# Last turn, gate logits and sigmoids moved into the expert block; first batch routed on three groups' scores; rows fetched in ascending order

## Chip, cores and metric

The kernel runs on 1 core of one Trainium2 chip. The time is the device time of one execution in microseconds (us). The granted TensorE clock is given as a share of full speed (1.00 is 2.4 GHz, 0.50 is 1.2 GHz).

## What is computed

Six sublayers on x of shape [2, 1024, 256] (2048 tokens of 256 numbers), each followed by a layer norm: a Hyena convolution, a cross attention, a slot mixer, a chunked self attention, a second cross attention, and a mixture of experts. The change touches the last two. Cut to them, the reference reads:

```python
w = softmax(Q @ K.T * scale + bias)                 # second cross attention
x = layernorm(x + w @ V)
scores = sigmoid(xf @ gate_weight.T)                # T = 2048 tokens, 32 experts
sfc = scores + e_score_correction_bias
masked = sfc where its group of 4 is among the 4 best of 8 groups, else 0
topk_idx = top_k(masked, 6)
tw = 2.5 * scores[topk_idx] / sum(scores[topk_idx])
routed = sum over experts e of combine[:, e] * (silu(xf @ gate_e.T) * (xf @ up_e.T)) @ down_e.T
shared = (silu(xf @ sg.T) * (xf @ su.T)) @ sd.T     # two shared experts of width 128
x = layernorm(x + routed + shared)
```

All data are fp32; only masks and counts of tokens are bf16.

## The kernel before

**Tiling.** The 2048 tokens are 16 tiles of 128 tokens (i), 8 units of two tiles (u), 4 groups of four tiles (g). `m.X` holds the tokens by rows, `m.XT` the same turned (features by tokens). A stage is a block: every engine runs its own written-out list of instructions and all meet at a barrier before the next block.

**Second cross attention** (`cross_attend`, layer 1). For each group TensorE (PE) transposes the weights and multiplies them by the values (`attend`), VectorE (DVE) adds and takes the layer norm's statistics (`norm_sum`, `norm_scale`, `norm_first` for the first tile of a unit), ScalarE (ACT) takes the roots and normalises the unit's second tile (`norm_root`, `norm_second`). PE then turns the unit (`norm_turn`, 4 transposes, L331), ACT copies it to `m.XT` (`norm_copy`, L337), and PE computes the gate's logits of a group (`gate_logits`, 16 records of 32 columns, L1851). After all four groups, ACT takes one sigmoid over all tiles (L1167), and the block ends.

**Expert block** (`experts`). Tokens are sorted by expert with DMAs through HBM buffers, in two batches: batch 0 is tiles 0 to 4, batch 1 tiles 5 to 15. Its steps:
- DVE routes a batch (`route`): it ends with the mask of the six experts of each token (L2235). PE counts and prefixes the mask (`positions`, `positions_late`), DVE makes row numbers (`places`, `places_late`) and the table of which expert owns each row tile (`own_tiles`, `own_offsets`; for the second batch `order_late`, `own_tiles_late` and PE's `owners_late`). In a token's list of six rows, k = 0 is the highest row number and k = 5 the lowest.
- Beside that, PE runs the shared experts: eight `gate_up` (each 8 records of 512 columns, L1998) and four `down` (16 records, L2009). ACT takes a Silu for each, DVE a product (`multiply_shared`, L2317). A `gate_up(n)` waits for the product n-2, a `down(q)` for the product 2q+1; DVE runs routing and products in one fixed order.
- GpSimd (POOL) spreads rows: 30 scatters for batch 0, then 66 for batch 1 (L1949). The SP queue fetches sorted tiles of 128 rows (L1934), the first one after all 30 scatters have landed.
- The loop runs over 158 row tiles (61 of batch 0, 97 of batch 1). Per tile PE turns the rows (L2079), multiplies by gate and up (L2094), turns the hidden rows (L2101), multiplies by down (L2107); ACT copies and applies Silu, DVE multiplies and copies, ACT stores the tile to HBM (L2172).
- POOL gathers each token's six output rows back (`bring_back`, L1957, 96 gathers, ring of 12 buffers), after `tiles_left(until)` has seen the stores of the tiles that can hold the row. For the last batch all six gathers of tile i wait for `until(i - 5)` = 61 + 6 (i - 4) + 31 tiles: 152 for i = 14, all 158 for i = 15. DVE adds each, times its share, to `m.X` (`take`, L2385). `due(j)` says how many takes DVE does in iteration j of the loop, 10 or more tiles after the stores that they wait for.
- After the loop: the remaining takes, the statistics, ACT's roots and normalisation (`normalise`: L2188 first tile, L315 second tile), and five output DMAs (L1942).

## Time and profile before

| | |
|---|---|
| median of 3 runs | 943.52 us (941.2 to 943.87) |
| the profiled execution: device time | 940.12 us |
| its span, first to last instruction | 938.3 us |
| PE matmul busy | 754.8 us, 80% |
| DVE busy | 640.4 us, 68% |
| ACT busy | 378.1 us, 40% |
| POOL busy | 313.0 us, 33% |
| mean granted clock | 0.914 |

The expert loop alone is over a quarter of the span. In the page's list of groups the loop's lines stand first: L2094, L2107 and L2079 for PE, L1949 and L1957 for POOL. The busy shares are means over stages with different limits; the chain of waits and the timeline say which engine ends last in each. A timeline row is: start, duration, engine, line, operation, output<-inputs, shape, count, and in brackets the idle time before it and what ended it. One fp32 matmul is two records, a transpose is one.

### The profile page before, as it was taken

How to read it: one execution, taken by the hardware profiler on the slowest of the kernel's cores; microseconds unless marked ns; L12 is line 12 of the kernel's file. 1: busy time of each engine (PE TensorE's matmuls, PEld its weight loads, DVE VectorE, ACT ScalarE, POOL GpSimd, SP SyncE). 2: the span in 40 equal slices, each digit the busy share in tenths (PEclk: the TensorE clock that was granted, in tenths of full speed). 3: DMA queues.
4: the chain of work that ended last, by engine and by line, in shares of the span. 5: the costliest groups of instructions: out<-in, count | busy, mean ns of one | idle time of the engine just before them, and what ended most of it. 6: DMA issues, size and time to landing. Idle time of an engine off the chain costs nothing. (4 is left out here: it accounts for less than half of the span.)

```text
span 938.3 us, 11922 instructions
## 1 busy us (share of the span) xinstructions
PE 754.8 (80%) x3176; PEld 514.0 (55%) x3176; DVE 640.4 (68%) x1506; ACT 378.1 (40%) x870; POOL 313.0 (33%) x276
## 2 busy tenths in 40 slices
PE   6695869933993687785599687898999999999990
PEld 2343424411441475563355465646888888888880
DVE  4969579899989768483759858555753335646565
ACT  4464340212011255522401243412566666666665
POOL 0620003100311400030015710067777747145664
PEclk9798889975998899797989899799999999999995
DMA  8000000000020105100099709422888768778875
GB/s 295 0 1 0 17 0 0 1 0 0 0 65 25 35 19 178 51 1 0 1 310 410 282 13 398 170 74 102 252 262 265 241 190 262 204 216 244 241 217 179
DMA packets 79001, 122.49 MB, mean 131 GB/s; under 512 B 13112, under 2 KB 63352, under 8 KB 77658
## 3 DMA queue, kind: packets, MB, share of 16 engines
q1 hardware_dynamic: 46450, 75.40, 24.1%
q0 software_dynamic: 9216, 25.18, 8.7%
q10 hardware_dynamic: 23272, 21.15, 6.5%
q8 instruction: 30, 0.49, 0.2%
q14 instruction: 33, 0.27, 0.1%
HBM read 64.81 MB, written 56.89 MB: 130 GB/s over the span
## 5 line engine op out<-in xcount | busy, mean ns | idle before, releaser
L2094 PE MATMUL PS<-EW,ex_xgT 128*128 x632 | 162.7, 380 | 0.3 <-ACT ex_xgT L2154 0.3
L1949 POOL DMA_INDIRECT sorted<-X,ex_row x96 | 99.0, 1031 | 80.0 <-DVE ex_row L2249 51.1
L2371 DVE TENSOR_TENSOR IV<-IV,PS 128x128 f32<-128x128 f32 x158 | 45.4, 287 | 111.6 <-ACT IV L2160 109.2
L2094 PEld LDWEIGHTS PS<-EW,ex_xgT 128*128 128x128 f32 x632 | 107.7, 190 | 8.8 <-issue 0.5
L2107 PE MATMUL PS<-EW,IV 128*128 x316 | 94.0, 380 | 0.3 <-DVE IV L2377 0.3
L2154 ACT ACTIVATE ex_xgT<-PS 128x256 f32<-128x256 f32 x158 | 60.7, 384 | 71.7 <-ACT zeros L2166 68.9
L1957 POOL DMA_INDIRECT IV<-sorted,ex_row x64 | 62.2, 972 | 49.6 <-issue 23.7
L2166 ACT ACTIVATE zeros<-PS 128x256 f32<-128x256 f32 x158 | 60.7, 384 | 24.9 <-PE PS L2107 24.1
L2107 PEld LDWEIGHTS PS<-EW,IV 128*128 128x128 f32 x316 | 59.8, 190 | 8.9 <-issue 0.8
L2079 PE MATMUL PS<-ident,ex_xg 128*128 128x128 f32 x316 | 60.4, 273 | 0.7 <-DMA ex_xg<-sorted 0.6
L437 POOL TENSOR_TENSOR X<-cv_sums 128x1024 f32<-128x1024 f32 x4 | 9.4, 2360 | 142.1 <-PE PS L757 127.3
L2079 PEld LDWEIGHTS PS<-ident,ex_xg 128*128 128x128 f32 x316 | 44.4, 141 | 17.0 <-issue 0.9
L2377 DVE COPY IV<-PS 128x128 f32<-128x128 f32 x158 | 45.4, 288 | 11.3 <-PE PS L2101 10.6
L331 PE MATMUL PS<-ident,X 128*128 128x128 f32 x160 | 24.8, 287 | 30.4 <-DVE X L309 18.9
L661 DVE SCALAR_TENSOR_TENSOR pj_taps<-pj_padded,cols,pj_taps 128x2048 f32<-128x2048 f32 x12 | 40.5, 3378 | 8.4 <-ACT pj_taps L641 8.2
L809 ACT ACTIVATE cv_z<-PS 128x512 f32<-128x512 f32 x16 | 8.7, 594 | 92.3 <-PE PS L757 88.0
L561 PE MATMUL PS<-XT,pj_w 128*128 128x512 f32 x96 | 45.3, 626 | 0.0
L2160 ACT ACTIVATE IV<-PS 128x128 f32<-128x128 f32 x158 | 43.8, 277 | 3.3 <-PE PS L2094 3.3
L249 PE MATMUL PS<-FW,ident 128*128 128x512 f32 x12 | 11.3, 1094 | 41.1 <-DVE cv_sums L450 24.2
L2101 PE MATMUL PS<-ident,IV 128*128 128x128 f32 x158 | 43.1, 273 | 0.0
L1957 POOL DMA_INDIRECT FW<-sorted,ex_row x32 | 31.3, 977 | 30.2 <-DMA sorted<-zeros 22.3
L285 DVE TENSOR_TENSOR X<-PS,X 128x512 f32<-128x512 f32 x40 | 27.2, 680 | 19.8 <-PE PS L1765 8.2
(413 smaller groups left out, 1627.6 us busy)
## 6 DMA issues: line engine op xcount, KB each, us to landing
ex_xg<-sorted SPq DMA_DIRECT2D x158, 128.0 KB
sorted<-zeros ACTq DMA_DIRECT2D x158, 128.0 KB
sorted<-zeros SPq DMA_DIRECT2D x1, 12800.0 KB, 54.5
EW<-in_experts SPq DMA_DIRECT2D x8, 1536.0 KB, 22.0
sorted<-zeros SPq DMA_DIRECT2D x1, 8192.0 KB, 27.0
XT<-in_xT SPq DMA_DIRECT2D x4, 512.0 KB, 8.4
X<-in_x SPq DMA_DIRECT2D x4, 512.0 KB, 5.5
FW<-in_forward SPq DMA_DIRECT2D x1, 1536.0 KB, 12.3
```

Of the source, the lines that this page charges most:

```text
L561: ins = t.matmul(m.PS[:, n % 4, :], W[:, k, c * P:(c + 1) * P], m.XT[:, k, g * BANK:(g + 1) * BANK], start=k == 0, stop=k == KD - 1)
L1949: pool.indirect_dma_start(m.sorted[b][:, :], bass.IndirectOffsetOnAxis(ap=row[:, i, k:k + 1], axis=0), m.X[:, i, :], None).then_inc(spread ...
L1957: pool.indirect_dma_start(yg(n), None, m.sorted[b][:, :], bass.IndirectOffsetOnAxis(ap=row[:, i, k:k + 1], axis=0)).then_inc(fetched[n % G ...
L2079: ins = t.transpose(m.PS[:, XB + j % 2, k * P:(k + 1) * P], XG[:, j % RING, k * P:(k + 1) * P], m.ident[:, :])
L2094: ins = t.matmul(m.PS[:, GB + j % 2, 0:D], XGT[:, j % 2, k, :], weights_of(j, k * D), start=k == 0, stop=k == KD - 1)
L2101: t.transpose(m.PS[:, TB + j % 2, 0:P], HG[:, j % 2, :], m.ident[:, :]).then_inc(h_turned, 1)
L2107: t.matmul(m.PS[:, DB + j % 2, 0:D], HGT[:, j % 2, :], weights_of(j, 2 * D), start=True, stop=True).then_inc(downed, 1)
L2154: a.activation(XGT[:, j % 2, :, :], m.PS[:, j % 2, 0:KD * P].rearrange("p (k t) -> p k t", k=KD), ACT.Copy).then_inc(x_ready, 1)
L2160: a.activation(SG[:, j % 2, :], m.PS[:, 2 + j % 2, 0:P], ACT.Silu).then_inc(silued, 1)
L2166: a.activation(Y[:, j % STORES, :], m.PS[:, 6 + j % 2, 0:D], ACT.Copy).then_inc(y_ready, 1)
L2371: v.tensor_tensor(HG[:, j % 2, :], SG[:, j % 2, :], m.PS[:, 2 + j % 2, P:2 * P], ALU.mult).then_inc(h_ready, 1)
L2377: v.tensor_copy(HGT[:, j % 2, :], m.PS[:, 4 + j % 2, 0:P]).then_inc(hT_ready, 1)
```

## The change

- **Cross attention, layer 1**: `gate_logits(g - 2)` now comes ahead of `norm_turn` of group g - 1, and into PSUM bank 1. The last two units (6 and 7, tiles 12 to 15) are not turned there, the fourth group's logits are not computed there, and the sigmoid is gone. PE ends with two warm-up matmuls of 512 columns whose output is unused.
- **Expert block, start**: PE first turns units 6 and 7, then `gate_up(0)`, then the fourth group's logits. ACT takes a sigmoid over the first three groups (12 tiles), copies the two turned units, makes the three bf16 constants, takes the sigmoid of the fourth group. DVE routes batch 0 after the first sigmoid.
- **Shared experts beside the second routing**: the mask comes ahead of `multiply_shared(4)`; `positions_late` moves from behind `down(1)` to behind `gate_up(4)`; `order_late` comes ahead of `multiply_shared(5)`; `multiply_shared(6)` moves into `places_late`; `own_tiles_late` comes ahead of `multiply_shared(7)`; `owners_late` ahead of `down(3)`.
- **Gathers of batch 1**: a token tile's six rows are fetched with k = 5 first and k = 0 last, and each waits for its own number of tiles, `until_pair` = 61 + 6 (i - 4) + 31 - k. `due` follows: every take of batch 1 comes 5 iterations earlier.
- **After the loop**: statistics of tile 14 ahead of the last six takes; scales of units 0 to 6 before them; between the last takes DVE normalises the first tiles of units 0 to 3, which ACT did before; the output DMAs wait on the new counters. ACT takes seven roots at once instead of six, and the seventh unit's root no longer stands behind twelve normalisations.

Two declarations of semaphores are left out below.

```diff
@@ -1135,14 +1135,16 @@
                         attend(g)
-                    if 1 <= g <= GROUPS:
-                        for u in (2 * g - 2, 2 * g - 1):
-                            norm_turn(t, m, s, u, turn_banks)
-                    if layer and g >= 2:
+                    if layer and 2 <= g <= GROUPS:
                         t.wait_ge(m.gate_loaded, 16)
...
                         t.wait_ge(s.xt_done, 2 * g - 2)
-                        gate_logits(t, m, g - 2, 0)
+                        gate_logits(t, m, g - 2, 1)
+                    if 1 <= g <= GROUPS - layer:
+                        for u in (2 * g - 2, 2 * g - 1):
+                            norm_turn(t, m, s, u, turn_banks)
+                if layer:
+                    warm_up(t, m, 2, W[:, 0:4, :])
@@ -1154,7 +1156,7 @@
                         a.activation(WT[:, g % 2, :], m.PS[:, 2, :], ACT.Identity).then_inc(wcopied, 1)
-                    if g >= 2:
+                    if 2 <= g <= GROUPS + 1 - layer:
                         for u in (2 * g - 4, 2 * g - 3):
@@ -1162,10 +1164,6 @@
                             norm_second(a, m, s, u)
-                if layer:
-                    a.wait_ge(m.logits, GROUPS)
-                    a.activation(m.score[:, :, :], m.PS[:, 0, :].rearrange("p (i e) -> p i e", i=TILES),
-                                 ACT.Sigmoid).then_inc(m.scored, 1)
@@ -1871,10 +1869,10 @@
     LATE_TILES = TILES - SPLIT
-    until = lambda n: FIRST[LAST] + TOP_E * (n + 1) + EXPERTS - 1
+    until_pair = lambda n: FIRST[LAST] + TOP_E * (pairs[n][1] - SPLIT + 1) + EXPERTS - 1 - pairs[n][2]
     batch_of = lambda j: max(b for b in range(LAST + 1) if FIRST[b] <= j)
     pairs = [(b, i, k) for b, (lo, hi) in enumerate(BATCHES[:-1]) for k in range(TOP_E) for i in range(lo, hi)]
-    pairs += [(LAST, i, k) for i in range(*BATCHES[LAST]) for k in range(TOP_E)]
+    pairs += [(LAST, i, k) for i in range(*BATCHES[LAST]) for k in reversed(range(TOP_E))]
     pairs_until = lambda b: TOP_E * BATCHES[b][1]
@@ -1937,8 +1937,11 @@
                     fetch(j)
-                for lo, hi in ((0, 2), (2, 4), (4, 6), (6, 7), (7, 8)):
-                    wait_normed(sp, s, hi)
+                for lo, hi, firsts, halves in ((0, 2, 2, 0), (2, 4, 4, 0), (4, 6, 4, 2), (6, 7, 4, 3), (7, 8, 5, 3)):
+                    sp.wait_ge(s.normed_first, firsts)
+                    sp.wait_ge(s.normed_second, hi)
+                    if halves:
+                        sp.wait_ge(normed_half, halves)
                     sp.dma_start(out[:, 2 * lo:2 * hi, :], m.X[:, 2 * lo:2 * hi, :]).then_inc(stored, 16)
@@ -1981,10 +1984,9 @@
                     bring_back(n)
-                for i in range(LATE_TILES):
-                    tiles_left(until(i))
-                    for k in range(TOP_E):
-                        bring_back(pairs_until(0) + TOP_E * i + k)
+                for n in range(pairs_until(0), len(pairs)):
+                    tiles_left(until_pair(n))
+                    bring_back(n)
@@ -2048,25 +2050,34 @@
+                for u in last_units:
+                    turned = m.PS[:, 4 + u % 2, :].rearrange("p (k i t) -> p k i t", k=KD, i=2)
+                    for k in range(KD):
+                        for i in range(2):
+                            ins = t.transpose(turned[:, k, i, :], m.X[:, 2 * u + i, k * P:(k + 1) * P], m.ident[:, :])
+                    ins.then_inc(rows_turned, 1)
                 t.wait_ge(m.shared_loaded, 16)
                 gate_up(0, 0, 0)
+                t.wait_ge(columns_set, 2)
+                gate_logits(t, m, GROUPS - 1, 1)
                 t.wait_ge(narrowed, 3)
...
                 positions()
+                t.wait_ge(m.scored, 2)
                 gate_up(1, 0, 1)
...
                 gate_up(4, 2, 0)
+                positions_late()
                 gate_up(5, 2, 1)
                 down(1)
-                positions_late()
                 gate_up(6, 3, 0)
...
                 down(2)
+                owners_late()
                 down(3)
-                owners_late()
@@ -2135,9 +2146,20 @@
+                def scores(lo, hi):
+                    a.wait_ge(m.logits, hi)
+                    a.activation(m.score[:, 4 * lo:4 * hi, :], m.PS[:, 1, 4 * lo * EXPERTS:4 * hi * EXPERTS].rearrange("p (i e) -> p i e", e=EXPERTS),
+                                 ACT.Sigmoid).then_inc(m.scored, 1)
+
+                scores(0, GROUPS - 1)
+                for n, u in enumerate(last_units):
+                    a.wait_ge(rows_turned, n + 1)
+                    a.activation(m.XT[:, :, 2 * u * P:(2 * u + 2) * P], m.PS[:, 4 + u % 2, :].rearrange("p (k t) -> p k t", k=KD),
+                                 ACT.Identity).then_inc(columns_set, 1)
                 a.wait_ge(m.dispatch_loaded, 16)
...
                     a.activation(dst[:, :], src_, ACT.Copy).then_inc(narrowed, 1)
+                scores(GROUPS - 1, GROUPS)
                 for q in range(GROUPS):
@@ -2182,19 +2204,18 @@
                 def normalise(u):
-                    if u < UNITS - 1:
+                    if 4 <= u < UNITS - 1:
                         a.wait_ge(s.scaled, u + 1)
                         x = m.X[:, 2 * u, :]
-                        a.activation(x, x, ACT.Identity, bias=s.shift[:, u, 0:1], scale=s.rstd[:, u, 0:1]).then_inc(s.normed_first, 1)
+                        a.activation(x, x, ACT.Identity, bias=s.shift[:, u, 0:1], scale=s.rstd[:, u, 0:1]).then_inc(normed_half, 1)
                     norm_second(a, m, s, u)
-                for u in range(UNITS - 2):
+                for u in range(UNITS - 1):
                     norm_root(a, m, s, u)
-                for u in range(UNITS - 2):
+                for u in range(UNITS - 1):
                     normalise(u)
-                for u in (UNITS - 2, UNITS - 1):
-                    norm_root(a, m, s, u)
-                    normalise(u)
+                norm_root(a, m, s, UNITS - 1)
+                normalise(UNITS - 1)
@@ -2230,9 +2251,9 @@
                     dve.wait()
+                    v.tensor_tensor(MASK[:, of, :], rest[:, of, 0:EXPERTS], masked[:, of, 0:EXPERTS], ALU.not_equal).then_inc(masks, 1)
                     if late:
                         multiply_shared(4)
-                    v.tensor_tensor(MASK[:, of, :], rest[:, of, 0:EXPERTS], masked[:, of, 0:EXPERTS], ALU.not_equal).then_inc(masks, 1)
@@ -2287,7 +2308,7 @@
-                def places_late():
+                def places_late(between):
@@ -2298,6 +2319,7 @@
                     dve.chain(v.scalar_tensor_tensor(in_new, flat(slot), 0.0, in_new, ALU.is_ge, ALU.mult))
+                    between()
                     dve.chain(v.tensor_tensor(in_new, in_new, flat(opened[:, 0:N, :]), ALU.add))
@@ -2355,13 +2377,13 @@
                 multiply_shared(1)
+                v.wait_ge(m.scored, 2)
                 route(SPLIT, TILES)
+                order_late()
                 multiply_shared(5)
-                order_late()
-                multiply_shared(6)
-                places_late()
+                places_late(lambda: multiply_shared(6))
+                own_tiles_late()
                 multiply_shared(7)
-                own_tiles_late()
                 own_offsets(1, 0)
@@ -2380,15 +2402,17 @@
                     v.wait_ge(fetched[n % GATHERS], nth(n, GATHERS))
-                    if k:
-                        v.wait_ge(taken, n if b == LAST else n - (BATCHES[b][1] - BATCHES[b][0]) + 1)
+                    if b == LAST and k < TOP_E - 1:
+                        v.wait_ge(taken, n)
+                    elif b < LAST and k:
+                        v.wait_ge(taken, n - (BATCHES[b][1] - BATCHES[b][0]) + 1)
                     v.scalar_tensor_tensor(m.X[:, i, :], yg(n), share[:, i, k:k + 1], m.X[:, i, :],
...
                     early = min(pairs_until(0), max(0, (j - FIRST[LAST] - LAG) * 4 // 3))
-                    return early + sum(until(n // TOP_E) + LAG + n % TOP_E <= j for n in range(len(pairs) - pairs_until(0)))
+                    return early + sum(until_pair(n) + LAG <= j for n in range(pairs_until(0), len(pairs)))
@@ -2413,13 +2437,22 @@
+                def last_stats(i):
+                    dve.chain(v.bn_stats(s.st[:, (UNITS - 1) % 2, i, :], m.X[:, 2 * (UNITS - 1) + i, :]))
+                    v.bn_aggr(s.mv[:, UNITS - 1, i, :], s.st[:, (UNITS - 1) % 2, i, :]).then_inc(s.stats, 1)
+
                 finish_takes(done, pairs_until_unit(UNITS - 2))
...
                     norm_sum(v, dve, m, s, u, None)
+                finish_takes(max(done, pairs_until_unit(UNITS - 2)), len(pairs) - TOP_E)
+                last_stats(0)
                 for u in range(UNITS - 1):
                     norm_scale(v, dve, s, u)
-                finish_takes(pairs_until_unit(UNITS - 2), len(pairs))
-                norm_sum(v, dve, m, s, UNITS - 1, None)
+                for u in range(4):
+                    take(len(pairs) - TOP_E + u)
+                    norm_first(v, m, s, u)
+                finish_takes(len(pairs) - TOP_E + 4, len(pairs))
+                last_stats(1)
                 norm_scale(v, dve, s, UNITS - 1)
...
```

## Rows read from the trace of the kernel before

**Rows 1.** The chain of waits that ended last (start, us, what), 610 to 660 us

```profile
614.89 1.20 POOL sorted L1949
...
653.15 2.42 DMA sorted<-X,ex_row
```

**Rows 2.** Timeline, second cross attention: start, us, engine, line, operation [idle before <-releaser]

```profile
568.72 1.94 PE L249 MATMUL PS<-XT,ident 128*128 128x512 f32 x4
...
592.42 1.87 PE L1851 MATMUL PS<-gate,XT 128*128 128x32 f32 x16
...
596.06 1.17 PE L331 MATMUL PS<-ident,X 128*128 128x128 f32 x8 [1.77 <-DVE X L309]
...
597.02 6.88 PE L1851 MATMUL PS<-gate,XT 128*128 128x32 f32 x32
597.88 1.28 ACT L1167 ACT_TABLE_LOAD   x1
603.93 0.60 ACT L1167 ACTIVATE score<-PS 128x512 f32<-128x512 f32 x1 [4.77 <-PE PS L1851]
```

**Rows 3.** Timeline, start of the expert block, first batch's routing

```profile
604.90 6.51 PE L1998 MATMUL PS<-XT,EW 128*128 128x512 f32 x8 [1.00 <-PEq L1064]
...
609.89 0.33 DVE L2235 TENSOR_TENSOR ex_mask<-IV 128x160 bf16<-128x160 f32 x1
...
611.33 0.28 PE L2019 MATMUL PS<-ones,ex_mask 128*32 128x1 bf16 x5
```

**Rows 4.** Busy time by stretch: PE, PEld, DVE, ACT, POOL, then granted clock, DMA share, GB/s

```profile
597.00:604.00 7.00, 6.90 (x34) 6.76 (x32) 0.00 (x0) 2.21 (x4) 0.00 (x0) 0.50 0.02 6
604.00:611.00 7.00, 6.10 (x8) 2.52 (x8) 4.77 (x41) 2.36 (x5) 0.00 (x0) 0.53 0.00 0
652.00:657.00 5.00, 5.00 (x18) 3.78 (x16) 0.48 (x1) 0.67 (x2) 3.78 (x5) 0.70 0.35 119
660.00:680.00 20.00, 20.00 (x113) 17.49 (x112) 16.58 (x39) 11.97 (x37) 16.04 (x14) 1.00 0.80 249
```

**Rows 5.** Timeline, end of the shared expert and the loop's first transposes

```profile
638.67 0.09 DVE L2279 MEMSET IV<- 128x32 f32 x1 [3.24 <-PE PS L2043]
...
645.29 3.62 PE L2009 MATMUL PS<-EW,FW 128*128 128x256 f32 x16
...
651.48 5.41 PE L2009 MATMUL PS<-EW,FW 128*128 128x256 f32 x16 [2.57 <-DVE FW L2317]
...
657.85 0.94 PE L2079 MATMUL PS<-ident,ex_xg 128*128 128x128 f32 x4 [0.65 <-DMA ex_xg<-sorted]
```

**Rows 6.** Timeline after the loop: last stores, gathers, accumulation, layer norm

```profile
909.92 0.33 ACTq L2172 DMA_DIRECT2D sorted<-zeros  x1
...
912.94 1.20 POOL L1957 DMA_INDIRECT FW<-sorted,ex_row  x1 [0.80 <-DMA sorted<-zeros]
...
917.11 0.33 ACTq L2172 DMA_DIRECT2D sorted<-zeros  x1
...
918.87 1.21 ACT L296 ACTIVATE ln_std<-ln_mv,eps 128x2 f32<-128x2 f32 x6
...
920.92 0.94 POOL L1957 DMA_INDIRECT IV<-sorted,ex_row  x1 [0.38 <-issue]
...
926.19 0.17 DVE L301 RECIPROCAL ln_rstd<-ln_std 128x2 f32<-128x2 f32 x1 [5.30 <-ACT ln_std L296]
...
927.17 1.19 POOL L1957 DMA_INDIRECT IV<-sorted,ex_row  x1 [0.30 <-DVE X L2385]
928.84 4.41 DVE L2385 SCALAR_TENSOR_TENSOR X<-IV,ex_share,X 128x256 f32<-128x256 f32 x8
933.28 0.75 DVE L288 BATCH_NORM_STATS2 ln_st<-X 128x6 f32<-128x256 f32 x2
...
935.08 0.41 DVE L309 TENSOR_SCALAR X<-X,ln_rstd,ln_shift 128x256 f32<-128x256 f32 x1
```

**Rows 7.** DMA issues from 900 us: operation, engine, count, median us from issue to landing

```profile
IV<-sorted,ex_row POOLq DMA_INDIRECT x16, 3.3
```

More of the change, by code:

```diff
@@ L1910, in experts @@
         gu_done, silu_done, prod_done, down_done, added = (sem(f"shared_{n}") for n in ("gu", "silu", "prod", "down", "added"))
+        rows_turned, columns_set = sem("rows_turned"), sem("columns_set")
+        last_units = (UNITS - 2, UNITS - 1)
         step, stored, narrowed, shares_set = sem("step"), sem("stored"), sem("narrowed"), sem("shares_set")
@@ L1917, in experts @@
         fetched = [sem(f"fetched{r}") for r in range(GATHERS)]
-        taken, based = sem("taken"), sem("based")
+        taken, based, normed_half = sem("taken"), sem("based"), sem("normed_half")
         x_turned, x_ready, gated, silued, h_ready, h_turned, hT_ready, downed, y_ready = (sem(f"tile_{n}") for n in (
```

## The prediction

> **What bounds the kernel now.** I read the chain of waits first. Its loop part is TensorE (PE) alone, tile after tile: between 660 and 680 us PE is busy 20.00 of 20.00 us [rows 4]. So the loop's rate stands still under this change, which alters nothing that PE does per tile, and the time can change at two places only: when the loop starts, and what follows its end.
>
> *Start.* The chain ahead of the loop is POOL's 30 scatters of batch 0: the first starts at 614.89, the last one's data is waited for from 653.15 [rows 1], and PE's first transposes follow at 657.85, released by a DMA [rows 5]. The first scatter in turn waits for the routing, and that for the block's start (604.90), for DVE's mask (ready at 609.89 + 0.33 = 610.22) and for PE, which comes to the count only at 611.33, behind a `gate_up` of 6.51 us [rows 3]. Ahead of that lies the end of the cross attention: PE computes the last two groups' logits from 597.02 for 6.88 us, then a sigmoid of 0.60 at 603.93 [rows 2]. PE has half its clock there: 0.50 granted from 597 to 604 and 0.53 from 604 to 611 [rows 4]. It fell after a gap of 1.77 us in PE's work [rows 2].
>
> *End.* After the last store (917.11) ACT takes six roots (918.87), then twelve normalisations, and only then the seventh unit's root, for which DVE sits idle 5.30 us until 926.19. Twelve takes follow (the last eight 4.41 us from 928.84), statistics at 933.28, and the last normalisation at 935.08; the span ends at 938.3 [rows 6]. POOL's last gather starts at 927.17, and gathers land 3.3 us later in the median [rows 6, 7], about 930.5, when DVE still has five takes to do (4.41 / 8 = 0.55 each). DVE is the bound of the end, POOL close behind.
>
> **The cross attention's end and the block's start.** All in the time of the profiled execution.
> - The third group's turn and the second group's logits swap places: 1.87 for the logits [rows 2] and about the same 1.17 as the last turn for the other, 594.3 as before. The copies behind them end about 595.0.
> - The third group's logits follow at once: 1.87 us at full clock, half of what the 6.88 us row held. Ends 596.9.
> - Two warm-ups: 1.94, what an equal pair takes at 568.72 [rows 2]. 598.8. ACT and DVE are through by 596.6 (their last normalisations end before the 597.88 table load and are not moved).
> - Barrier: the old sigmoid ends at 604.53, PE starts at 604.90 [rows 2, 3]: 0.37. The expert block starts at 599.1, 5.8 us earlier.
> - New on the path is the sigmoid's table load: in the trace it lay under PE's logits (1.28 at 597.88, with 4.77 us of idle time behind it [rows 2]); now nothing covers it. 1.28 + 0.50 for 384 columns (512 took 0.60): scores at 600.9.
> - The mask took 610.22 - 604.90 = 5.3 us from the block's start; the same now from the scores: 606.2. It could be 0.2 less, since the memsets ahead are now covered.
> - PE must be free then. It has the two turns (1.17 [rows 2]), one `gate_up` (eight records of 512 columns, four of which take 1.94 with their run-in: 3.5 to 3.9) and 1.87 of logits: 6.5 to 6.9 us, ready at 605.6 to 606.0, just ahead of the mask. I take 606.3 for both together.
> - The count starts at 606.3 instead of 611.33: **5.0 us gained** for the first scatter, and so for all 30, whose pace does not change. If PE's clock is low through these steps, `gate_up` costs 6.51 and the logits 3.4 as seen in [rows 2, 3], and the gain shrinks to between 0 and 3.
>
> At this place a rule of the Trainium skill speaks against the change. The trace shows 1.28 us for a table load, and ACT goes on after it: 597.88 + 1.28 = 599.16, with nothing of ACT's due. The page "ScalarE: Activation LUTs", section "What ACT_TABLE_LOAD costs", adds a drain of about 1.38 us to each switch between sets. By that page, as an estimate, the gain here would be 3.6 instead of 5.0 and the forecast 1.4 us later; the trace does not bear it out where ACT is busy, because the roots start at 918.87, within 1.8 us of the last store at 917.11, with a table load between them [rows 6].
>
> **The shared experts beside the second routing.** Their end must not become the new bound. Before, PE starts the last `down` 2.57 us late, waiting for a product, and it takes 5.41 instead of 3.62 us [rows 5] since the clock had fallen (0.70 over 652 to 657 [rows 4]). Both go: DVE's 3.24 us wait before `order_late` [rows 5] goes because the count comes one `gate_up` and one `down` earlier, so DVE has finished row numbers and the product for the last `down` sooner. Shared work then ends about 2.57 + 1.8 - 1 (the added waits for `added`) = 3.4 us earlier than now relative to the block, say 4 us ahead of the first fetched tile. The second batch's list is needed when the 30 scatters are done and comes earlier than before. So the bound stays POOL's scatters and the start gains the whole 5.0.
>
> But PE then sits idle for about 4 us ahead of the loop, where it sat 0.65 before [rows 5]. Gaps of 1.77 and 2.57 us were each followed by half clock [rows 2, 4, 5], so I expect the loop's first tiles at half clock. Price: the `down` that ran through such a spell lost 5.41 - 3.62 = 1.8 us [rows 5]; the spell here falls partly on the start-up, where PE waits anyway, or lasts somewhat longer. I take **2.0 us lost**, between 0 and 3.5. The Trainium skill ("TensorE: Matmul & The Clock Gate", "HAM oscillation — how this bites in real kernels") states the same danger, that a wait of PE between two bursts makes the next one start cold; without it, the sum would be 2.0 lower.
>
> **In the loop** nothing is on the path: batch 1's takes come 5 tiles earlier, and so do their gathers' waits. A gather now waits per tile: one per tile time of the loop (657.85 to 917.11 over 158 tiles is 1.64 us with run-in and run-out [rows 5, 6], so about 1.63), against POOL's pace of 0.94 + 0.30. Five waits instead of one added 0.08 us where they were already met (idle 0.38 against 0.30 [rows 6]).
>
> **The end.** DVE, from its own rows:
> - The four takes right behind the loop (0.59 each) move into it; five takes of tile 14 (2.9) and its statistics (half of 0.75, plus the aggregation, 0.55) come ahead of the scales. DVE was free at 926.19 - 5.30 = 920.9, of which the scales of six units took about 1.8, waiting for the roots. So its takes and statistics end at 918.8 - 2.3 + 3.5 = 920.0, when the roots (918.87 + 1.21 [rows 6], one more: 0.2) are nearly all there.
> - Seven scales of about 0.3: 922.0. Four takes with four normalisations (0.59 + 0.41 [rows 6]): 926.0. Two takes: 927.2. Statistics of one tile: 0.55, to 927.7.
> - From the aggregated statistics to the span's end it was 938.3 - (933.28 + 1.05) = 4.0. Ends at 931.7: **6.6 us gained**.
> - Next in line: the last gather. A store's landing let POOL go 3.0 us after its issue (909.92 to 912.94 [rows 6]); 917.11 + 3.0 + 0.4, landed 3.3 later [rows 7]: 923.8, 2.8 us before its take. ACT: 7 roots, 10 normalisations of 0.49 from 920.3, then 925.2, ahead of the last root. Output: three of the five transfers start close together behind the fourth DVE normalisation (926.0); if they were to hold the last one up it costs up to 1.5. I take 0.1 off for it: **6.5**.
>
> **Sum.** Span 938.3 - 5.0 + 2.0 - 6.5 = 928.8. The profiled execution lay at 940.12, 1.8 above its span, so 930.6; the median of the runs shown, 943.52, is 3.4 above the profiled one, so **934.0 us** as a median, 9.5 us or 1.0% faster.
>
> **Rivals.**
> - *Low clock in the head too.* [...] Warm-ups and `gate_up` cost up to double: 2 to 4 us of the 5.0 go. For it: the same engine history up to 594. Against: the gap is closed and two full-width matmuls stand behind. Time 936.8. Chance 0.25.
> - *The end is bound by gathers or outputs.* Stores that take 5 us to land instead of 3.0, and the outputs behind one another: 2 to 3 us of the 6.5 go. Time 936.5. Chance 0.15.
> - *The head does not do what it says*: PE's shared work or the first fetch ends when it ends now, because `order_late` ahead of a product holds the next `gate_up`. The loop starts as before, only the end gains: 938.3 - 6.5 + 5.2 = 937.0. Chance 0.07.
> - *No fall before the loop.* Then 934.0 - 2.0 = 932.0. Chance 0.10.
> - *The table load costs more than its row.* The rows leave room for 918.87 - 917.11 - 0.33 - 1.28 = 0.15 us beside it where ACT is busy [rows 6]; if at the block's start it took as much again as its own 1.28, the head gains 3.7 and the time is 935.3. Chance 0.03. The Trainium skill's drain, above, is such a cost.
> - *Slower: POOL falls behind in the loop.* Each of batch 1's 66 gathers now has four more waits. If gather plus waits takes more than a tile's 1.63 us, POOL slips each time, takes wait for it, and with them the products that feed PE. At 2.0 us it is 66 * 0.37 = 24 us, less some 7 us of slack (takes are due 10 tiles or 16 us after the stores; landing 5, gather 1 and its landing 3 are taken off): +17 on 934, 951. It decides from 0.38 us of extra waits per gather; the trace shows 0.08. Chance 0.05.
>
> **How the numbers follow.** Likeliest: head 5.0, 2.0 lost, end 6.5, with 0.35 of the chance, 934.0. 0.3% is 2.8 us, about what a measurement of this kernel can tell from no change: 940.7 to 946.3 is "same". All cases but the last lie below 940.7; with something for what I have not seen, faster 0.90, same 0.05, slower 0.05. The range must hold the bounds of the head (0 to 5.2), the low clock (0 to 3.5) and the end (4 to 7): 930.0 to 939.0.
>
> **What would show it.** Right: the first scatter near 609.9 (against 614.89); the loop's first transposes near 652.9, with a granted clock of 0.5 around it; the idle time before L301 for the last unit gone, the last gather near 921 to 922, the last statistics near 927.5 less the loop's 3.0. Wrong, if the clock at 597 to 604 is 0.50 (head), if PE's last shared `down` ends later than the first fetch (then the order beside the second routing costs), or if DVE's takes in the loop wait for DMA and PE shows idle time there.

## The result, and the profile after

The changed kernel takes 932.32 us (median of 7 runs, 928.58 to 937.32), the kernel before, on the same chip, 942.09 (7 runs, 940.08 to 943.87). The ratio is 0.9901 with a 95% interval of 0.9872 to 0.993: 9.8 us faster, where 9.5 had been worked out. The profiled execution took 933.86, its span is 932.1.

The page of the changed kernel: its span, the busy time of the engines, and the shares of the engines in the chain of waits:

```profile
span 932.1 us, 12038 instructions
PE 760.5 (82%) x3180; PEld 517.5 (56%) x3180; DVE 639.2 (69%) x1510; ACT 375.7 (40%) x867; POOL 315.1 (34%) x276
...
PE 28%; POOL 3%; issue 1%; DMA 1%; DVE 1%; ACT 0%; ACTq 0%; POOLq 0%; DVEq 0%
```

PE is still the loop's only bound and nothing of its work was taken out; what moved is at the loop's two ends.

**A yardstick inside the trace.** The two spans differ by 6.2 us only (938.3 and 932.1), less than the medians. They can't be compared directly: code that is the same in all kernels here ran at different paces in different executions. The last such instructions are the third group's weighted sums of values (L1123) in the second cross attention. The timeline has them in the kernel before, and then in the changed one, as

```profile
582.06 1.99 PE L1123 MATMUL PS<-x_val,x_wT 128*128 128x256 f32 x8 [0.69 <-ACT x_wT L1156]
```

```profile
586.86 1.99 PE L1123 MATMUL PS<-x_val,x_wT 128*128 128x256 f32 x8 [0.69 <-ACT x_wT L1158]
```

so 4.8 us later after the change, which has changed nothing up to there. Below, "behind the anchor" is the distance from this instruction's start in the same trace. From the anchor to the end of the span it was 356.2 us and is 345.2: 11.0 less. Of these, 4.1 lie ahead of the last store (335.0 to 330.9) and 6.9 behind it (21.2 to 14.3).

**The head.** Timeline of the changed kernel, end of the cross attention and start of the expert block, which answers to [rows 2, 3]:

```profile
598.02 2.38 PE L1849 MATMUL PS<-gate,XT 128*128 128x32 f32 x16 [0.83 <-ACT XT L337]
600.21 3.23 PE L249 MATMUL PS<-x_w,ident 128*128 128x512 f32 x4
603.82 1.28 ACT L2151 ACT_TABLE_LOAD   x1 [4.13 <-PEq L1064]
603.86 1.06 PE L2057 MATMUL PS<-ident,X 128*128 128x128 f32 x8 [0.42 <-PEq L1064]
604.76 3.60 PE L2000 MATMUL PS<-XT,EW 128*128 128x512 f32 x8
605.11 0.49 ACT L2151 ACTIVATE score<-PS 128x384 f32<-128x384 f32 x1
608.20 1.87 PE L1849 MATMUL PS<-gate,XT 128*128 128x32 f32 x16
610.48 0.32 DVE L2254 TENSOR_TENSOR ex_mask<-IV 128x160 bf16<-128x160 f32 x1
610.95 0.26 PE L2021 MATMUL PS<-ones,ex_mask 128*32 128x1 bf16 x5 [0.89 <-DVE ex_mask L2254]
...
614.49 1.20 POOL L1952 DMA_INDIRECT sorted<-X,ex_row  x1 [46.22 <-DVE ex_row L2270]
```

The expert block starts 17.0 us behind the anchor (603.86), against 22.8 before (604.90): 5.8 nearer. The first scatter is 27.6 behind it, against 32.8: 5.2 nearer. The 3.23 of the warm-ups was 1.94 in the plan: the clock had fallen.

Busy time and clock of the changed kernel by stretch (columns as in [rows 4]):

```profile
597.00:600.00 3.00, 2.17 (x18) 2.01 (x16) 2.42 (x11) 2.39 (x6) 0.00 (x0) 0.89 0.97 410
600.00:602.00 2.00, 2.00 (x4) 1.02 (x5) 0.00 (x0) 0.00 (x0) 0.00 (x0) 0.50 0.30 119
...
603.00:611.00 8.00, 6.69 (x36) 4.29 (x35) 4.78 (x41) 4.04 (x9) 0.00 (x0) 1.00 0.00 0
657.00:660.00 3.00, 2.45 (x7) 1.85 (x8) 0.00 (x0) 0.75 (x2) 2.39 (x3) 0.56 0.87 284
661.00:680.00 19.00, 19.00 (x108) 16.61 (x107) 16.00 (x38) 11.33 (x34) 15.04 (x14) 1.00 0.78 239
```

Half clock (0.50) falls on the warm-ups, full clock on `gate_up` behind them, and half clock returns at the loop's first tile.

**The start of the loop**, timeline, answering to [rows 5]:

```profile
650.99 3.69 PE L2011 MATMUL PS<-EW,FW 128*128 128x256 f32 x16 [0.47 <-ACT XT L2147]
657.36 1.07 PE L2090 MATMUL PS<-ident,ex_xg 128*128 128x128 f32 x4 [2.67 <-DMA ex_xg<-sorted]
658.62 2.07 PE L2105 MATMUL PS<-EW,ex_xgT 128*128 x4 [0.19 <-ACT ex_xgT L2176]
```

The last `down` is short again (3.69, was 5.41) and PE waits 2.67 us for the first tile. Its first gate-and-up group takes 2.07, where the kernel before, at full clock (1.00 over 658 to 661), has 1.13:

```profile
659.07 1.13 PE L2094 MATMUL PS<-EW,ex_xgT 128*128 x4 [0.28 <-ACT ex_xgT L2154]
```

**The end**, chain of waits of the changed kernel (start, us, what), answering to [rows 6]:

```profile
917.40 0.39 ACT zeros L2188
917.81 2.27 DMA sorted<-zeros
...
921.75 0.95 POOL IV L1960
922.69 0.30 issue
923.00 3.02 DMA IV<-sorted,ex_row
...
926.04 0.50 DVE X L2409
...
927.24 0.30 ACT ln_std L296
...
927.97 0.60 ACT X L315
```

Timeline of the same stretch:

```profile
919.57 1.40 ACT L296 ACTIVATE ln_std<-ln_mv,eps 128x2 f32<-128x2 f32 x7
...
923.00 1.04 POOL L1960 DMA_INDIRECT IV<-sorted,ex_row  x1 [0.30 <-issue]
...
925.27 0.47 DVE L2409 SCALAR_TENSOR_TENSOR X<-IV,ex_share,X 128x256 f32<-128x256 f32 x1
926.04 0.48 DVE L2409 SCALAR_TENSOR_TENSOR X<-IV,ex_share,X 128x256 f32<-128x256 f32 x1 [0.30 <-DMA IV<-sorted,ex_row]
```

The wait of 5.30 us for the seventh unit's root is gone: seven roots stand together. What ends last is now the last store, its landing (2.27), POOL's three last gathers at 1.25 us each and the landing of the last (3.02); DVE waits 0.30 us for it.

### The profile page after: what moved, and what is told of

Same layout as the page of the kernel before. It is cut to its first block and busy times, and to the rows that moved or that the text cites. A ratio compares the mean times of both kernels' runs of the same rounds, so it can differ in the third digit from the quotient of the medians.

```text
span 932.1 us, 12038 instructions
## 1 busy us (share of the span) xinstructions
PE 760.5 (82%) x3180; PEld 517.5 (56%) x3180; DVE 639.2 (69%) x1510; ACT 375.7 (40%) x867; POOL 315.1 (34%) x276
## 5 line engine op out<-in xcount | busy, mean ns | idle before, releaser
L2090 PEld LDWEIGHTS PS<-ident,ex_xg 128*128 128x128 f32 x316 | 44.8, 142 | 18.9 <-issue 3.2
L331 PE MATMUL PS<-ident,X 128*128 128x128 f32 x152 | 24.4, 294 | 23.8 <-DVE X L309 14.6
```

What stands on the lines that cost most here:

```text
L2090: ins = t.transpose(m.PS[:, XB + j % 2, k * P:(k + 1) * P], XG[:, j % RING, k * P:(k + 1) * P], m.ident[:, :])
```

## The experiments

"Ratio" is against the runs of the kernel before that were taken beside each kernel (medians 941.94 to 942.40 for the experiments), 95% interval in brackets. Distances are from the anchor of each kernel's own trace.

| kernel | median us (runs) | ratio | first scatter | last store | last store to end |
|---|---|---|---|---|---|
| before | 942.09 (7) | 1 | 32.8 | 335.0 | 21.2 |
| changed | 932.32 (7) | 0.9901 [0.9872, 0.993] | 27.6 | 330.9 | 14.3 |
| changed, once more | 934.52 (4) | 0.9915 [0.9898, 0.9933] | 27.4 | 332.4 | 15.1 |
| head_only | 941.66 (12) | 0.9993 [0.9976, 1.001] | 28.8 | 332.6 | 21.3 |
| end_only | 936.39 (6) | 0.9934 [0.9921, 0.9947] | 30.5 | 333.0 | 14.3 |
| order_only | 941.75 (12) | 0.9987 [0.9976, 0.9998] | 32.7 | 337.3 | 20.7 |
| norm_only | 939.74 (9) | 0.9969 [0.9955, 0.9982] | 32.6 | 335.7 | 18.9 |
| warm_loop | 931.80 (5) | 0.9892 [0.9874, 0.991] | 29.2 | 332.0 | 14.8 |
| no_warm_up | 929.07 (6) | 0.9866 [0.9845, 0.9887] | 26.3 | 330.5 | 14.6 |
| four_groups | 939.09 (12) | 0.9973 [0.9958, 0.9987] | 32.5 | 337.7 | 14.2 |
| table_twice | 933.81 (6) | 0.9908 [0.9887, 0.9928] | 29.0 | 332.9 | 14.2 |
| keep_busy | 931.21 (4) | 0.9878 [0.986, 0.9896] | 26.4 | 328.1 | 14.3 |
| head_no_warm_up | 939.63 (6) | 0.9971 [0.9955, 0.9987] | 26.3 | 330.1 | 21.3 |
| old_shared_order | 933.57 (5) | 0.9903 [0.9884, 0.9922] | 28.2 | 331.6 | 13.9 |

**head_only**: the cross attention, the scores and the order beside the second routing as changed; gathers, takes and layer norm as before.

> The parts of the change up to the loop alone (cross attention's end, sigmoids and last turn in the expert block, order beside the second routing); gathers, takes and layer norm as before. Yardstick inside a trace, because all that lies ahead of it is the same code and still differs by some us from one execution to the next: the start of the third group's weighting matmuls (L1123), 582.06 before and 586.86 after. From there it is 32.8 us to the first scatter before and 27.6 after. My theory (head and end gain separately): 27.6 here too, the last store 4.1 us nearer than before (335.05 to 331), the end as before, time 4.1 us less (ratio 0.996). Rival (the loop's start at half clock gives the gain back): first scatter 5 us nearer, last store unchanged, ratio 1.000.

By time it gives 0.7 us where I expected 4.1, and by its interval no more than 2.3; by its trace the first scatter is 4.0 us nearer and the last store 2.4. Alone, the head is not to be told from no change.

**end_only**: the other half of the diff, `until_pair`, `reversed(range(TOP_E))`, `due` and all that follows the loop.

> The parts from the gathers on alone: ascending order with a wait per row, takes 5 iterations earlier, roots, scales, normalisations and outputs in the new order; all ahead of the loop as before. Theory: from the last store to the span's end 14.3 us as after, where before took 21.2; time 6.9 us less, ratio 0.9927. Rival (the end gains only because the loop ends otherwise, or the waits per gather slow the loop): the store to end distance shrinks but the loop of 158 tiles takes longer than the 259.3 us from first transposes to last store, ratio above 0.996.

21.2 to 14.3 us behind the last store, and 6.2 us by time: the end as forecast. The whole change lies 2 to 3 us below it (0.9934 to 0.9901 and 0.9915): that is what the head adds, though the intervals overlap a little.

**order_only** and **norm_only** cut that half in two. The first has these lines and the waits, `bring_back` loop and `due` that follow from them:

```diff
-    until = lambda n: FIRST[LAST] + TOP_E * (n + 1) + EXPERTS - 1
+    until_pair = lambda n: FIRST[LAST] + TOP_E * (pairs[n][1] - SPLIT + 1) + EXPERTS - 1 - pairs[n][2]
-    pairs += [(LAST, i, k) for i in range(*BATCHES[LAST]) for k in range(TOP_E)]
+    pairs += [(LAST, i, k) for i in range(*BATCHES[LAST]) for k in reversed(range(TOP_E))]
```

and the second the rest of it (layer norm and output transfers), of which two places are shown:

```diff
-                for u in range(UNITS - 2):
+                for u in range(UNITS - 1):
                     norm_root(a, m, s, u)
...
+                for u in range(4):
+                    take(len(pairs) - TOP_E + u)
+                    norm_first(v, m, s, u)
```

> Of the end only the ascending gathers, their waits and the earlier takes; the layer norm in the old order. Theory: VectorE still waits for the seventh unit's root behind twelve normalisations of ScalarE and then has eleven takes to do, so only about one take is saved: last store to end 20.6 instead of 21.2, ratio 0.999 to 1.000. Rival (the gathers are what ended last, the order alone brings the gain): 15 to 17 us, ratio 0.994.

> Of the end only the new order of statistics, roots, scales and normalisations; gathers in bursts of six in the old order. Theory: VectorE is ready for the last takes early and then waits for GpSimd, whose last gather starts 10 us after the last store (927.17 against 917.11) and lands 3.3 later; from the last take on it is 6.1 us to the end, so 19.4 instead of 21.2, gain 1.8, ratio 0.998. Rival (the root behind the twelve normalisations was all there was): 15 us, ratio 0.993.

The first saves 0.5 us behind the last store, the second 2.3, both together 6.9. The traces show what is left in each. order_only, timeline: the rows come early and DVE still sits waiting for the root.

```profile
931.13 0.17 DVE L301 RECIPROCAL ln_rstd<-ln_std 128x2 f32<-128x2 f32 x1 [5.30 <-ACT ln_std L296]
```

norm_only, chain of waits: the root is early and POOL, with gathers still to issue behind the last stores, is late.

```profile
920.59 2.62 DMA sorted<-zeros
...
927.96 0.94 POOL IV L1960
...
929.21 1.02 POOL IV L1960
...
930.53 3.75 DMA IV<-sorted,ex_row
934.31 0.49 DVE X L2387
```

Its last gather starts 9.9 us behind the last store (920.6); in the changed kernel it is 5.2 (917.8, 923.0). Two serial chains ended close together, and cutting both gives more than the two cuts by themselves.

**warm_loop**: `warm_up(t, m, 2, m.EW[:, EXPERTS, 0:BANK], 3)` ahead of the loop, where PE idles.

> The changed kernel with three matmuls of 512 columns, output unused, between the shared experts' last product and the loop, where TensorE sits idle 2.67 us. Theory (the loop's first tiles lose about 1.2 us to the half clock that follows this gap: first transposes to the steady row of gates is 7.67 us against 6.57 before): granted clock 1.00 at the loop's start, that distance 6.6 again, time 1 to 1.5 us less than the changed kernel. Rival (the first tiles wait for fetched rows and for ScalarE anyway): distance unchanged within 0.3 us; or the matmuls end after the first rows arrive and cost what they overlap, up to 1 us.

The clock is 1.00 at the loop's start in its trace and the first group takes 1.13 instead of 2.07, but the time (0.9892 against 0.9901) doesn't tell it from the changed kernel: the 1 to 1.5 us that I expected were not seen.

**no_warm_up**:

```diff
-                if layer:
-                    warm_up(t, m, 2, W[:, 0:4, :])
```

> The changed kernel without the two warm-up matmuls at the end of the cross attention. Theory: in the profiled execution they ran at half clock (3.23 us instead of 1.94) and the clock came back only at their end; without them the expert block starts 3.2 us earlier, but the first shared gate_up (3.60) and the fourth group's logits (1.87) run at half clock (6.5 and 3.4) and TensorE comes to the count late, so that the first scatter is 0 to 2 us later. Rival (they only delay the barrier): first scatter 3 us earlier, time 3 us less.

My expectation of a later first scatter fell. The rival had the time right (3 us less) and the scatter only in its direction (1.3 us earlier, not 3): without the warm-ups the kernel is 3.3 us faster than with them (929.07 and 932.32). Against the changed kernel's second set of runs (after_again) the intervals are just apart (0.9887 and 0.9898), against its first set they overlap (0.9887 and 0.9872). The traces are clearer: in the three kernels without the warm-ups the first scatter is 26.3 to 26.4 us behind the anchor, in the six with them, four_groups left out, 27.4 to 29.2. Timeline and busy time of no_warm_up:

```profile
601.37 1.28 ACT L2149 ACT_TABLE_LOAD   x1 [1.15 <-PEq L1064]
603.15 5.36 PE L1998 MATMUL PS<-XT,EW 128*128 128x512 f32 x8
608.04 0.33 DVE L2252 TENSOR_TENSOR ex_mask<-IV 128x160 bf16<-128x160 f32 x1
608.35 1.87 PE L1847 MATMUL PS<-gate,XT 128*128 128x32 f32 x16
610.14 0.28 PE L2019 MATMUL PS<-ones,ex_mask 128*32 128x1 bf16 x5
```

```profile
600.00:606.00 6.00, 5.56 (x17) 3.89 (x17) 2.84 (x24) 3.38 (x8) 0.00 (x0) 0.50 0.16 66
```

The block starts 14.0 us behind the anchor (601.37 - 587.40) instead of 17.0. `gate_up` then does run at half clock (5.36 instead of 3.60), so PE reaches the count only at 610.14, 1.8 us after the mask, where the changed kernel has 0.15. 3.0 are gained and 1.6 given back: the count is 22.7 behind the anchor instead of 24.1. The warm-ups cost more than the slow `gate_up`, because the barrier ahead of the block waits for them and ACT and DVE wait with it, while the slow `gate_up` lies beside the sigmoid and the mask. These rows show 1.3 us; the medians show more (this profiled execution, 934.29, was the slowest of its six), and where the rest lies isn't seen.

**four_groups**: the first routing waits for all scores, `v.wait_ge(m.scored, 2)` ahead of `route(*BATCHES[0])`.

> The changed kernel, but VectorE routes the first batch only after the second sigmoid (all four groups), so one edit is undone: routing on three groups' scores. Theory (mask and count are on the path, TensorE is ready for the count at the same time as the mask): the mask starts at the second sigmoid's end, 4.8 us later, first scatter 4.7 later, of which the loop's start keeps 4 to 4.7 since all 30 scatters follow; time 4 to 5 us more, that is as slow at the loop's start as before. Rival (something else held the scatters): under 2 us.

The first scatter comes 4.9 to 5.1 us later, as expected, and the kernel is 4.6 to 6.8 us slower than the changed one. Where the first batch waits for all scores, the moved logits bring the first scatter next to nothing (32.5, before 32.8); routing it on three groups' scores is what the head lives on.

**table_twice**: `load_table(a, m, ACT.Sqrt)` ahead of `scores(0, GROUPS - 1)`.

> The changed kernel with one more table switch (a square root of 1 column) ahead of the first sigmoid, so that the block starts with two table loads instead of one. Theory (the load is on the path and costs its row): first scatter 1.28 + 0.1 to 0.2 us later, time 1.4 us more. By the Trainium skill, page ScalarE: Activation LUTs, section What ACT_TABLE_LOAD costs, a switch costs about 2.66 us with its drain: then 2.7 us. Rival (TensorE's count is what the scatter waits for, the mask has slack): under 0.7 us.

The edit was inert as a switch: the square root's table was still loaded from the attention, and the timeline has one activation of 0.20 more and the same single load:

```profile
604.72 0.20 ACT L263 ACTIVATE unread<-eps 128x1 f32<-128x1 f32 x1 [5.00 <-PEq L1064]
604.93 1.28 ACT L2151 ACT_TABLE_LOAD   x1
606.22 0.49 ACT L2151 ACTIVATE score<-PS 128x384 f32<-128x384 f32 x1
```

So it doesn't measure a second switch, and its time (0.9908) is the changed kernel's. But it and the changed kernel show ACT going on 0.01 us behind a load of 1.28 (604.93 + 1.28 = 606.21; 603.82 + 1.28 = 605.10).

**after_again** is the changed kernel once more.

> The changed kernel itself again, as the yardstick of this group on the same chip. Its seven runs so far lie between 928.58 and 937.32 us. Expected: median 931 to 934, ratio 0.990. If the seven were an unlucky draw (rival), 928 to 930, and then taking the warm-up matmuls out was worth nothing.

The median is 934.52, just above the 931 to 934 expected and away from the 928 to 930 of the rival: the first seven runs were not slow by chance.

**keep_busy**: no_warm_up with four matmuls of 512 columns ahead of the loop.

> The changed kernel without the two warm-up matmuls at the cross attention's end and with four matmuls of 512 columns, output unused, ahead of the loop. Theory: the first brings 3.3 us (929.07 against 932.32 so far), the second keeps the clock at 1.00 over the loop's first tiles and brings the 1.2 to 1.5 us that they lose; median about 927.5 to 928, ratio 0.985. Rival (the loop's start does not depend on the clock, or the four matmuls end after the first rows have arrived): 929 or more, ratio 0.9866 or above.

```profile
651.79 3.60 PE L249 MATMUL PS<-EW,ident 128*128 128x512 f32 x8
655.83 0.83 PE L2088 MATMUL PS<-ident,ex_xg 128*128 128x128 f32 x4 [0.44 <-DMA ex_xg<-sorted]
```

In its trace they fill PE's wait and the clock stays (1.00 over 656 to 660, against 0.50 in no_warm_up); its last store is 2.4 us nearer to the anchor than no_warm_up's. The medians don't confirm it: 0.9878 and 0.9866, with intervals that overlap, and 931.21 us lies in the rival's range (929 or more), not at the 927.5 to 928 expected. What the loop's start would give at full clock is between nothing and 2.4 us.

**head_no_warm_up**: head_only without the warm-ups.

> The parts up to the loop alone, without the warm-up matmuls. With them these parts gave 0.7 us (ratio 0.9993, 0.9976 to 1.001). Theory (the warm-ups at half clock cost 3 us of the 5 that the head was to bring): first scatter 36 us or less behind the first group's weighting matmuls, where before has 41.7 and the head with warm-ups 37.9; time 3.5 to 4 us less than before, ratio 0.996. Rival (the head brings nothing by itself, whatever is ahead of the barrier): ratio 0.999 to 1.000.

2.8 us by time (the interval excludes no change), short of the 3.5 to 4 expected, and 2.0 below head_only, whose interval it overlaps. The first scatter is 35.3 us behind the first group's weighted sums (614.37 - 579.09), as expected. By median and by trace the warm-ups cost in both pairs.

**old_shared_order**: the order beside the second routing as before, on DVE and PE.

> The changed kernel with the order beside the second routing undone: mask behind the product, late positions behind the second down, products ahead of order_late, places_late and own_tiles_late, owners_late last. Theory: TensorE's last shared down then ends 2 to 4 us later relative to the count (43.7 us now, 45.6 before), just about when the first rows arrive (46.4 us behind the count), so the loop starts 0 to 2 us later and has less of a gap before it; time +0 to +1.5 us. Rival (this order is what makes the head's gain count): the loop starts 3 us later or more, time +3.

Same time as the changed kernel (0.9903, 0.9901). The idle time and the half clock are back ahead of the last `down`, and it ends just as the first rows arrive:

```profile
654.05 5.41 PE L2011 MATMUL PS<-EW,FW 128*128 128x256 f32 x16 [2.65 <-DVE FW L2338]
...
659.70 0.66 PE L2090 MATMUL PS<-ident,ex_xg 128*128 128x128 f32 x4
660.75 1.13 PE L2105 MATMUL PS<-EW,ex_xgT 128*128 x4 [0.40 <-ACT ex_xgT L2176]
```

The loop's transposes come 47.5 us behind the count instead of 46.4, but the clock is full there and the first group takes 1.13. What the reordering gains in time it gives back in clock.

## Why the prediction held, point by point

- **The end**, 6.5 forecast, 6.9 measured from the last store. The total was right, its terms and its bound were not, and part of the agreement is luck. The last store stands at 917.81 here and at 917.11 in the working, so distances from it are compared. I had the last gather start 3.4 us behind it (920.5) and land 2.8 us before its take. POOL could start it only 5.2 us behind (923.0), since three gathers queue at 1.25 us each behind the store's landing, and the working had only one. It landed 8.2 us behind the store (926.02). DVE would have been ready for the last take at 7.9 (925.74) instead of 9.5 (926.6), as a take and a normalisation in turn took 0.72 us and not 1.00; it waited 0.30 us. The rest was longer than worked out: from the last statistics (their end, 927.20) to the span's end 4.9 us instead of 4.0, where 0.1 had been put for the output transfers. The other traces with the whole new end show that the bound changes from execution to execution. In after_again, warm_loop and no_warm_up the last take waits 1.8 to 2.2 us for its gather, and behind the statistics 4.0 to 4.1 us follow; in the other six it waits 0 to 0.3 us and 4.8 to 5.1 us follow. Last store to end is 13.9 to 15.1 in all nine. So the rival "bound by gathers or outputs" came true in small; no run tests the output transfers by themselves.
- **The head**, first scatter: 5.0 forecast; 5.2 in the profiled pair. That agreement is luck in part. Over the four traces with the old head it lies 32.2 us behind the anchor in the mean (30.5 to 32.8), over six with the new head and warm-ups 28.4 (27.4 to 29.2; four_groups is left out): 3.8. One term that failed is "Two warm-ups: 1.94", with the logits ahead of them at 1.87: they took 3.23 to 3.76 and, in five of the six, 1.94 to 2.75 (3.42 in warm_loop). That was the rival "low clock in the head too", as far as the barrier. Behind it the rival was wrong: the warm-ups brought the clock back, and `gate_up` took 3.60 to 3.62. The other term was put at nothing: "594.3 as before". PE's waits for DVE's normalisations at the turns of the second and third group (1.19 and 0.24 us) go, since the logits now stand ahead of the turns. Timeline before, then changed:

```profile
585.25 1.12 PE L331 MATMUL PS<-ident,X 128*128 128x128 f32 x8 [1.19 <-DVE X L309]
```

```profile
590.39 1.07 PE L331 MATMUL PS<-ident,X 128*128 128x128 f32 x8
...
596.79 1.08 ACT L337 ACTIVATE XT<-PS 128x512 f32<-128x512 f32 x2 [1.58 <-PE PS L331]
```

The fourth group's weighted sums start 7.2 us behind the anchor before (589.23) and 5.7 in all ten traces with the new head (592.58 here). The copies that the last logits wait for end 11.0 us behind it (597.87), where the working had 12.9 (595.0). The slower logits and warm-ups took nearly all of these 1.9 us back, and the block starts at 17.0, as worked out (599.1).

- **That two warm-ups belong in the sum at all** was taken over from the change without asking. Against them stood a number of my own: the mask needs 5.3 us from the scores, so PE had time for a slow `gate_up`. no_warm_up shows the answer.
- **The table load**: 1.28 us and the sigmoid 0.01 behind it. The load was on the path as forecast. The Trainium skill ("ScalarE: Activation LUTs", "What ACT_TABLE_LOAD costs") adds a drain to each switch; the trace shows no such time here (load until 605.10, sigmoid from 605.11), so this rival fell. The cost of one more switch was not measured.
- **The shared experts** left the path as forecast, the loop's first transposes are 5.3 us nearer. PE's idle time ahead of the loop is 2.67 us, not about 4.
- **Half clock at the loop's start**, 2.0 forecast. It came (0.56 over 657 to 660, a first group of 2.07 instead of 1.13), and from the first transposes to the last store it takes 260.45 us instead of 259.26: 1.2 lost. Over the six other kernels with the new head and 1.35 to 3.90 us of idle time there it is 261.1 to 262.6, over the four with the old head 259.3 to 261.6; the means, 261.6 (with the changed kernel) and 260.1, differ by 1.5. The three kernels with the new head in which the clock was full there have 260.2 (warm_loop), 259.4 (keep_busy) and 259.4 (old_shared_order). The closest pair is order_only and norm_only, the same code up to there with the same 2.41 us of idle PE: in the first the clock fell at the loop's second group (0.81 over 661 to 664) and the loop took 261.6, in the second it stayed at 1.00 and the loop took 260.0. So idle time did not always bring the fall, and by these lengths the fall cost about 1 to 3 us. The Trainium skill's rule that a wait of PE between two bursts makes the next one start cold ("TensorE: Matmul & The Clock Gate", "HAM oscillation — how this bites in real kernels") agrees with the changed kernel's rows (2.67 us idle, then 0.56), not with norm_only's; the page's example has longer waits.
- **Head less clock**, 5.0 - 2.0 = 3.0 forecast: to the last store the profiled pair shows 4.1, the means of the same four and six traces 335.3 and 332.1, so 3.2 (two of the six had full clock at the loop's start); by time it adds 2 to 3 us beside the end.
- **Slower, by POOL falling behind**: it didn't happen. The loop's length with the new gathers (end_only 259.7) is that of the kernel before (259.3).
- **The level**: 932.32 against 934.0. Most of the difference is that the forecast stood on a median of 943.52 for the kernel before, and on this chip it was 942.09.

What stays open: head_only gains 0.7 us by time (at most 2.3) while its trace and the pair end_only to the whole change say 2 to 3. The intervals don't exclude each other, and no run tells whether the head is worth less when the end is long.

## What to carry to other kernels

Where two chains end close together, such as the roots that DVE waits for and the gathers that POOL issues, work out what is late next before pricing either: here the parts gave 0.5 and 2.3 us, and 6.9 together. A total that comes out right can hide terms that don't: check each against the trace. A warm-up ahead of a barrier is paid by every engine behind the barrier, so set it against what the slow instructions behind it would really delay; here it was better left out. And when a change is a hundredth of the span, measure distances in the trace from the last instruction that both kernels share.

## What the runs showed that was not expected

- Executions of one program differ by up to 8.7 us (928.58 to 937.32), and code ahead of any edit differs by up to 6.0 us at the anchor (582.06 to 588.08), which is as much as either half of the change. The granted clock falls at different places in them; what sets them apart was not found.
- Through 6.88 us of the gate's logits PE was busy throughout and the granted clock stayed at 0.50 [rows 2, 4]. After the change it fell during another stretch of logits, with 0.83 us of idle time ahead of it (0.89 over 597 to 600, 0.50 over 600 to 602), and was 1.00 from 603 on, behind the warm-ups.
- An activation starts 0.01 us behind a table load (605.10 and 605.11).
- POOL issues a scatter of 128 rows every 1.27 us (0.97 and 0.30 of idle time before it) and a gather every 1.25 (0.95 and 0.30); the landing of the last gather was 3.02 us, that of the last store 2.27.
